# Dilated-neighbour removal: a table of unrolled rounds per block, and a new order of the work beside them

### What is the reference?

```python
def _dilate_pattern(adj_bool, mask_b):          # T_DIL = 10, K_DIL = 2
    N = adj_bool.shape[0]
    def step(carry, n):
        row = jnp.take(carry, n, axis=0)
        nbi = row.astype(jnp.int32)
        num = jnp.sum(nbi)
        sf = jnp.where(num > T_DIL, (num + K_DIL - 1) // K_DIL, 1)
        rank = jnp.cumsum(nbi)
        rm = row & (rank % sf == 0)
        valid = (mask_b[n] != 0) & (num > 1)
        rm = jnp.where(valid, rm, False)
        keep = ~rm
        carry = carry.at[n].set(row & keep)
        carry = carry.at[:, n].set(carry[:, n] & keep)
        return (carry, None)
    out, _ = jax.lax.scan(step, adj_bool, jnp.arange(N))
    return out

def _dilate(adj, mask):
    keep = jax.vmap(_dilate_pattern)(adj > 0, mask)
    return adj * keep.astype(adj.dtype)

def _sage(x, adj, Wr, Wx, b, mf):
    ...
```

### Which lines change?

`FAST_ROUNDS` becomes a table with one number of rounds per block: 2, 4, 4, 3, 3, 4, 4, 3 in place of eight times 4. The work beside the rounds moves to a function `beside(nb, j)`; what has no round of its own in a short block follows that block's last round. All far codes of the block before (`second`, `third`) come in step 0, and ScalarE's `distances` of these groups come first; `current` of each group and `far_counts` of the first two come a step later than before, so that `current` of `third` and `far_counts` of `second` stand behind the matmul of the flag's sum. In blocks with fewer than four rounds both halves of the next block's codes are made in step 1.

```diff
--- before.py
+++ after.py
@@ -20,7 +20,7 @@
 BN_EPS = 1e-5
 NORM_EPS = 1e-12
 DENSE_ROW = 10.0
-FAST_ROUNDS = 4
+FAST_ROUNDS = (2, 4, 4, 3, 3, 4, 4, 3)
 INT16 = 1024.0
 
 
@@ -488,7 +488,7 @@
 def removal_phase(nc, z, A, K):
 
     B, N, NB = z.B, z.N, z.NB
-    R, SLOW, RING, TF = FAST_ROUNDS, P, 3, 5
+    SLOW, RING, TF = P, 3, 5
     T8 = K["T8"]
     SPLIT = 4
     by_vector = [4, 3, 2, 1] + [0] * (NB - 4)
@@ -547,6 +547,12 @@
         def beyond_counts(nb):
             return pl[:, 16 + nb, :]
 
+        def rounds_up_to(nb, k):
+            return sum(FAST_ROUNDS[:nb]) + k + 1
+
+        def few(nb):
+            return FAST_ROUNDS[nb] < 4
+
         def wide(nb):
             return 2 * P if nb < NB - 1 else P
 
@@ -662,6 +668,39 @@
                                 mm = add(pk[:, h, b:b + 1], hit[:, b, h * P:(h + 1) * P], K["ones16"][:, 0:1])
                     mm.then_inc(done, 1)
 
+                def beside(nb, j):
+
+                    prev, more = nb - 1, nb < NB - 1
+                    if j == 0:
+                        if more:
+                            near_counts(nb)
+                            row_counts(nb + 1)
+                        if nb + 2 < SPLIT:
+                            row_counts_beyond(nb + 2)
+                        if nb == 0:
+                            codes(1, 0)
+                            codes(1, 1)
+                        if nb > 0:
+                            far_codes(prev, second)
+                            far_codes(prev, third)
+                    if j == 1:
+                        if more and nb > 0:
+                            codes(nb + 1, 0)
+                            if few(nb):
+                                codes(nb + 1, 1)
+                        if nb > 0:
+                            current(prev, first)
+                    if j == 2:
+                        if more and not few(nb):
+                            codes(nb + 1, 1)
+                        if nb > 0:
+                            current(prev, second)
+                            far_counts(prev, first)
+                    if j == 3:
+                        if nb > 0:
+                            current(prev, third)
+                            far_counts(prev, second)
+
                 pe.wait_ge(pl_clear, 1)
                 row_counts_beyond(0)
                 row_counts(0)
@@ -673,32 +712,14 @@
                     prev = nb - 1
                     more = nb < NB - 1
                     spans = range(2) if more else range(1)
-                    for k in range(R):
-                        lost(nb, spans if k == R - 1 else range(1), par_ready, hit_ready, nb * R + k + 1, lost_ready)
-                        if k == 0:
-                            if more:
-                                near_counts(nb)
-                                row_counts(nb + 1)
-                            if nb + 2 < SPLIT:
-                                row_counts_beyond(nb + 2)
-                            if nb > 0:
-                                far_codes(prev, second)
-                                current(prev, first)
-                        if k == 1:
-                            if more:
-                                codes(nb + 1, 0)
-                            if nb > 0:
-                                far_codes(prev, third)
-                                current(prev, second)
-                                far_counts(prev, first)
-                        if k == 2:
-                            if more:
-                                codes(nb + 1, 1)
-                            if nb > 0:
-                                current(prev, third)
-                                far_counts(prev, second)
+                    for k in range(FAST_ROUNDS[nb]):
+                        final_round = k == FAST_ROUNDS[nb] - 1
+                        lost(nb, spans if final_round else range(1), par_ready, hit_ready, rounds_up_to(nb, k), lost_ready)
+                        for j in range(k, 3 if final_round else k + 1):
+                            beside(nb, j)
                     pe.wait_ge(moved_ready, nb + 1)
                     add(pk[0:1, 2, :], K["ones16"][:, 0:1], moved[:]).then_inc(flag_sum, 1)
+                    beside(nb, 3)
                     if nb > 0:
                         far_counts(prev, third)
                     if more:
@@ -770,15 +791,17 @@
                     more = nb < NB - 1
                     if nb > 0:
                         distances(prev, second)
-                        current(prev, first)
+                        distances(prev, third)
                     if more:
                         codes(nb + 1, 0)
+                        if few(nb):
+                            codes(nb + 1, 1)
                     if nb > 0:
-                        distances(prev, third)
-                        current(prev, second)
-                    if more:
+                        current(prev, first)
+                    if more and not few(nb):
                         codes(nb + 1, 1)
                     if nb > 0:
+                        current(prev, second)
                         current(prev, third)
                     if more:
                         distances(nb, first)
@@ -900,17 +923,18 @@
                         v.tensor_scalar(beyond[(nb + 1) % 2][:], beyond_counts(nb + 1), -4096.0, None, ALU.add).then_inc(bias_ready, 1)
                     dve.drain()
                     limits(nb)
-                    for k in range(R):
-                        if k == R - 1:
+                    for k in range(FAST_ROUNDS[nb]):
+                        final_round = k == FAST_ROUNDS[nb] - 1
+                        if final_round:
                             v.tensor_copy(kprev, pk[:, 0, :])
-                        parameters(pk[:, 0, :] if k else None, par_ready, k == R - 1)
-                        hits(nb, wide(nb) if k == R - 1 else P, hit_ready)
+                        parameters(pk[:, 0, :] if k else None, par_ready, final_round)
+                        hits(nb, wide(nb) if final_round else P, hit_ready)
                         if nb > 0 and k < 3:
                             staying(prev, (first, second, third)[k])
-                        if k == R - 1 and more:
+                        if final_round and more:
                             candidates(nb + 1, 0)
                             candidates(nb + 1, 1)
-                        dve.wait_ge(lost_ready, nb * R + k + 1)
+                        dve.wait_ge(lost_ready, rounds_up_to(nb, k))
                     v.tensor_tensor(moved[:], pk[:, 0, :], kprev, ALU.not_equal).then_inc(moved_ready, 1)
                     far_parameters(nb, False)
                     go = dve.value_load(flag_bits, min_val=0, max_val=FLAG_MAX)
```

### Where does the old version spend its time?

How to read it: one execution, slowest core, us unless ns; L and a number is a source line. 1 busy time by engine, 2 the same in 40 slices (tenths; PEclk the granted TensorE clock), 3 DMA queues, 4 the chain that set the end, 5 groups by cost and what they waited for, 6 DMA issues and landing times. The chain is left out here.

```text
span 1309.4 us, 28755 instructions
## 1 busy us (share of the span) xinstructions
PE 1174.6 (90%) x10649; PEld 1013.2 (77%) x10665; DVE 801.0 (61%) x2849; ACT 588.6 (45%) x1533; POOL 114.8 (9%) x129
## 2 busy tenths in 40 slices
PE   4999687986699889998989999899998899998998
PEld 4999665654487777787879999699998599996554
DVE  5998577767456666556535354444545466666983
ACT  4878365666635544545222433413334432232441
POOL 3442000000000000000000000031323010110000
PEclk9999898887799999999999999999999899999999
DMA  8967011110354655644317575145665336452921
GB/s 320 326 258 284 8 25 31 29 24 13 134 192 186 232 226 226 241 178 190 133 49 274 213 304 193 49 157 216 272 245 223 129 130 251 182 211 104 407 85 49
DMA packets 105521, 229.05 MB, mean 175 GB/s; under 512 B 34528, under 2 KB 53152, under 8 KB 105376
## 3 DMA queue, kind: packets, MB, share of 16 engines
q1 hardware_dynamic: 104656, 227.07, 47.1%
q10 hardware_dynamic: 720, 0.07, 0.0%
HBM read 185.70 MB, written 37.75 MB: 171 GB/s over the span
## 5 line engine op out<-in xcount | busy, mean ns | idle before, releaser
L1421 PE MATMUL lay_acc<-lay_z,k_otheradj 128*128 128x128 f32 x1024 | 118.4, 277 | 0.0
L1421 PEld LDWEIGHTS lay_acc<-lay_z,k_otheradj 128*128 128x128 f32 x1024 | 117.2, 194 | 0.0
L1421 PE MATMUL lay_acc<-lay_z,k_keepadj 128*128 128x128 f32 x1024 | 117.0, 275 | 0.0
L1421 PEld LDWEIGHTS lay_acc<-lay_z,k_keepadj 128*128 128x128 f32 x1024 | 115.6, 192 | 0.0
L1469 ACT ACTIVATE lay_junk<-lay_o 128x128 bf16<-128x128 f32 x128 | 37.7, 295 | 125.0 <-DVEq L1558 124.8
L1152 ACT ACTIVATE fuse_dist<-fuse_prank,k_kb 128x512 f16<-128x512 f32 (+2 forms) x96 | 55.3, 576 | 76.4 <-PE fuse_prank L1043 73.1
L1535 DVE TENSOR_TENSOR lay_o<-lay_ring,k_vec 128x512 f32<-128x512 f32 x32 | 22.1, 692 | 105.1 <-PE lay_ring L1414 105.1
L1515 POOL TENSOR_TENSOR lay_bl<-k_vec,k_mask 128x256 f32<-128x256 f32 x32 | 21.2, 662 | 615.4 <-DVEq L1548 611.6
L1043 PE MATMUL fuse_prank<-k_fore,k_T 128*128 128x128 fp8e5 (+3 forms) x416 | 63.8, 293 | 10.8 <-PEq L140 7.6
L333 PE MATMUL att_acc<-att_rhs,att_adjT 128*128 128x130 f32 x512 | 59.9, 280 | 14.1 <-POOLq L285 12.3
L333 PEld LDWEIGHTS att_acc<-att_rhs,att_adjT 128*128 128x128 f32 x512 | 59.2, 196 | 14.6 <-POOLq L285 12.4
(11 more groups left out here) (293 smaller groups left out, 2662.9 us busy)
## 6 DMA issues: line engine op xcount, KB each, us to landing
k_keepadj<-in_adj_cols SPq DMA_DIRECT2D x28, 1024.0 KB, 9.3
k_keepadj<-keptT SPq DMA_DIRECT2D x12, 2048.0 KB, 11.1
k_otheradj<-keptT SPq DMA_DIRECT2D x12, 2048.0 KB, 11.0
att_adjT<-in_adj_cols SPq DMA_DIRECT2D x16, 1024.0 KB, 8.4
k_otheradj<-in_adj_cols SPq DMA_DIRECT2D x16, 1024.0 KB, 10.0
keptT<-k_keepadj SPq DMA_DIRECT2D x16, 1024.0 KB, 4.5
keptT<-k_otheradj SPq DMA_DIRECT2D x16, 1024.0 KB, 4.1
lay_rowf<-in_adj_rows SPq DMA_DIRECT2D x32, 512.0 KB, 14.6
```

The lines of the kernel that those rows point to most:

```text
L1421: mm = t.matmul(acc[i % 2][k][:, ib % HB, :], adjT[i % 2][:, jb, ib * P:(ib + 1) * P], zz[i % 2][:, jb, :], start=(jb == 0), stop=(jb == N ...
```

### What were the times without the change?

| | us |
|---|---|
| time before, median of 3 runs (lowest, highest) | 1316.06 (1312.14, 1316.32) |
| the profiled execution | 1311.1 |
| its span in the profile | 1309.4 |
| busy in the span: TensorE, VectorE, ScalarE | 1174.6, 801.0, 588.6 |
| first to last round of the removal (first and last `ev`) | 160.3 to 331.0 |

### Faster or slower?

Faster: a run takes 1.3% less time than it did.

| | us |
|---|---|
| before, median (lowest, highest) | 1316.19 (1312.14, 1317.25) |
| after, median (lowest, highest) | 1297.19 (1295.96, 1300.16) |
| ratio, 95% interval | 0.9865 [0.9838, 0.9891] |
| span of the profiled execution, before and after | 1309.4 and 1295.5 |
| `ev` instructions, one per round, before and after | 32 and 27 |

The kernel is 17.8 us faster by the ratio, with an interval from 14.3 to 21.3 us. Twenty-seven rounds ran, just those of the table, so no flag started a loop.

The account below looks back on a forecast made before the run. No engine is full; waits between VectorE and ScalarE bound each block. Rounds (10.5 us) and earlier distances (10 us) sum to 20.5 us, less a 3.5 us tail: 17 us saved, 1299 us, between 1289 and 1310.

Parts of the forecast that it names:

- The removed rounds: Removal: five of 32 rounds go, at 2.68 us each worth up to 13.4 us; 10.5 us counted as gained.
- tail: Blocks 4 to 6: own columns and counts put behind the flag delay the next block's sums, costing 3.5 us in all.
- ScalarE's idle time of 28.8 us: At each block's end ScalarE waits for VectorE's parameters, 28.8 us in eight waits; the 20.5 us of gains stay below it.
- The waits for distances: VectorE's waits in two forms of `staying`, 9.7 and 6.7 us; moving distances forward gains 10 of 16.4 us.
- The short blocks: Block 0 gives 3 of its 5.4 us, as codes become exposed; the three others about 2.5 us each, 7.5 together.
- The risk that a block needs more rounds than the table gives it: Any block: one flag starts 128 further rounds, at least 343 us, time about 1640 us; slower had chance 0.07.

### Why was the prediction right, and where its sum was not?

The forecast was 1299 us, 17 us less than before; measured were 1297.19 us, and 17.8 us less by the ratio. The forecast's mechanism, that VectorE and ScalarE wait for each other and that the new order takes such waits away, holds. But it added two parts that do not add, and that its total came so near is in part luck: several of its terms were off, and their errors cancelled.

**The removed rounds and the new order were counted apart, 10.5 and 10 us less a tail of 3.5 us.** That is the step that does not hold. With the table alone the kernel took 1312.26 us, ratio 0.9998 [0.9983, 1.0013]: five rounds went, and no gain could be resolved. With the new order alone, four rounds in every block, it was 0.9944, 7.4 us faster. With both it was 0.9865, 17.8 us faster. The main cause of the gain is therefore the pair: dividing the last two ratios gives the table 10.4 us on top of the new order, uncertain by about 4 us, against 0.3 us without it. Blocks 3 and 4 show it: the table alone took 0.5 us off them, the order alone 3.4 us, both together 7.1 us. ScalarE gets the far distances and the next block's codes ahead of the own columns, and a short block's last round then finds its inputs. In the old order a block with three rounds waited for just these: in block 3 VectorE waited 1.97 us for the last distances and 3.31 us for the codes, and the block took 25.17 us in place of 25.33 us. To have TensorE's list make these codes earlier, without the rest of the order, left 2.15 us of that wait, since ScalarE takes its work in a fixed list; the kernel's gain of 1.7 us there is not clear of nothing (ratio 0.9987 [0.9973, 1.0001]).

That the 10.4 us match the 10.5 us counted for the rounds is no proof of that count. By the traces the table shortens block 0 by 5.1 us on top of the order, but 3.5 us of this only undo what the order alone had cost that block; in blocks 3 and 4 it gives 3.7 us, and in block 7 it gives 1.3 us, which undo most of the 1.5 us that the order alone had cost there.

One other cause was not separated. TensorE, whose busy time is close to full in these blocks (19.7 of the 21.4 us of block 3 after the change), had a mean granted clock of 0.91 and 0.87 in blocks 3 and 4 with the table alone and of 0.97 and 0.92 with both; for nearly the same matmuls it was busy 41.9 us and 37.7 us there. How much of the gain of these blocks came with the higher clock, and whether the order brought it, stays open.

**ScalarE's idle time of 28.8 us as the room for the gain.** This held. It fell to 10.0 us while ScalarE's busy time stayed (588.6 and 588.9 us over the whole kernel). With 46 small operations put ahead of ScalarE's own-column passes, some 9 us of busy time, the kernel before took about 3 us longer and the changed one 8.4 us; blocks 3 and 4 grew by nothing and by 5.9 us. Of the 5.9 us, 2.9 us lie in the stretches with the additional work, so that ScalarE sets the pace at the end of these blocks now; the other 3.0 us lie ahead of it, where TensorE ran at a lower granted clock. ScalarE's timeline of the changed kernel at the end of block 3, and the start of block 4 on VectorE:

```profile
246.51 0.90 ACT L781 ACTIVATE k_T<-rem_ring,rem_minus 128x768 fp8e5<-128x768 f32 x1 [0.18 <-issue]
247.59 0.90 ACT L781 ACTIVATE k_T<-rem_ring,rem_minus 128x768 fp8e5<-128x768 f32 x1 [0.18 <-issue]
248.73 0.40 ACT L769 ACTIVATE rem_dist<-rem_cand,rem_shift 128x128 f16<-128x128 f16 x1 [0.24 <-issue]
```

```profile
249.15 0.17 DVE L919 TENSOR_TENSOR rem_w<-rem_pl,rem_w 128x8 f32<-128x8 f32 x1 [1.86 <-PEq L726]
```

ScalarE goes from one own-column pass to the next and on to the distances of the next block with gaps of 0.2 us, and VectorE's next block waits 1.86 us for counts that TensorE can make only behind these passes.

**The waits for distances.** Of 16.4 us the forecast counted 10 as gained; they fell to 4.9 us, by 11.5 us. With the last block's form of the wait, which grew, it is 8.6 us, from 18.9 to 10.3 us.

**The tail, 3.5 us, laid to the place behind the flag.** The ends of blocks 3 to 6, from the comparison to the next counts, grew from 10.7 to 15.8 us, by 5.1 us, and 4.3 us of that lie in blocks 3 and 4, which have a round less, where the forecast had blocks 4 to 6. Its cause was named wrongly. With the same work put ahead of the flag's sum the kernel took 1296.91 us, no less within the uncertainty, and in block 3 the wait appeared at the flag in place of the counts. With the new order and four rounds in every block, the work stood behind the flag too, and the four ends took 11.3 us. What holds the ends of blocks 3 and 4 is the backlog of ScalarE's own-column passes, which a short block no longer hides behind a fourth round; the rows above show it.

**The short blocks.** The forecast had 3 us for block 0 and 7.5 us for blocks 3, 4 and 7. Block 0 gave 1.6 us: two rounds of 2.7 us went, but its last round waits for codes that TensorE makes between the two rounds that are left. VectorE's timeline of the changed kernel in block 0 has

```profile
170.76 0.43 DVE L882 TENSOR_SCALAR rem_final<-rem_cand 128x1024 bf16<-128x1024 f16 x1 [3.28 <-ACT rem_cand L752]
...
172.92 0.43 DVE L882 TENSOR_SCALAR rem_final<-rem_cand 128x1024 bf16<-128x1024 f16 x1 [1.40 <-ACT rem_cand L752]
```

and 4.68 us of the removed 5.4 us come back as these waits. Block 7 gave nothing (16.61 us against 16.47 us): its rounds end 3.8 us earlier, but ScalarE has its last own columns and a normalisation of 3.18 us to do before it starts the final distances, and VectorE waits 4.94 us. ScalarE's rows there, then VectorE's:

```profile
318.69 0.47 ACT L781 ACTIVATE k_T<-rem_ring,rem_minus 128x256 fp8e5<-128x256 f32 x1 [0.18 <-issue]
319.43 3.18 ACT L122 ACTIVATE k_h<-k_X,rem_n_stat 128x128 f32<-128x128 f32 x8 [0.26 <-issue]
322.52 3.40 ACT L769 ACTIVATE rem_dist<-rem_cand,rem_shift 128x128 f16<-128x128 f16 x7
```

```profile
322.96 0.35 DVE L905 SCALAR_TENSOR_TENSOR k_T<-rem_dist,k_kd,k_T 128x128 fp8e5<-128x128 f16 x1 [4.94 <-ACTq L774]
```

Blocks 3 and 4 gave 7.1 us, more than the 5 us counted for their rounds, because the order and the round both act there.

**The risk that a block needs more rounds than the table gives it** did not come true: 27 rounds ran, and none of the 128-round loops, which the forecast had priced at 343 us.

### What carries over to other kernels?

When an engine's work is cut, ask first what the freed time will wait for: five rounds fewer of VectorE's chain gave 0.3 us, nothing that could be resolved, while ScalarE's list had the needed results behind others, and 10.4 us once they stood ahead. The gains of two changes to engines that hand work to and fro need not add; price the second one with the first in place. To see which engine sets the pace, add a known load to it in both kernels and compare block by block, in the stretch where the load stands: some 9 us of ScalarE work cost about 3 us before and 8.4 us after, but in the two blocks that differed only 2.9 of 5.9 us lay where the load was.

### What did the runs show of the hardware?

TensorE's granted clock bears on block 0. The kernel before made the first half of block 1's codes at half the clock and the second at nearly the full clock; the changed kernel makes both, one after the other, at half the clock nearly to their end. The windows of the kernel before (from:to, us, then busy us of PE, PEld, DVE, ACT and POOL, then the granted clock as a share of full speed):

```profile
164.60:167.50 2.90, 2.90 (x33) 2.40 (x33) 2.17 (x16) 0.00 (x0) 0.00 (x0) 0.50 0.00 0
167.50:169.30 1.80, 1.80 (x36) 1.56 (x34) 1.16 (x12) 1.57 (x4) 0.00 (x0) 0.91 0.02 5
```

and the same view of the kernel after:

```profile
164.60:168.00 3.40, 3.40 (x73) 3.03 (x71) 2.59 (x18) 0.00 (x0) 0.00 (x0) 0.50 0.03 5
168.00:170.50 2.50, 2.50 (x19) 2.00 (x17) 0.00 (x0) 1.34 (x4) 0.00 (x0) 0.50 0.01 3
```

The level of 0.50 is 1.2 GHz, where full speed is 2.4 GHz. TensorE's timeline of the kernel before gives the price, from one graph's codes to the next:

```profile
165.21 0.53 PE L590 MATMUL rem_ring<-k_back,k_T 128*128 128x256 fp8e5 x2
...
165.85 0.53 PE L590 MATMUL rem_ring<-k_back,k_T 128*128 128x256 fp8e5 x2
...
168.14 0.33 PE L590 MATMUL rem_ring<-k_back,k_T 128*128 128x256 fp8e5 x2
...
168.47 0.33 PE L590 MATMUL rem_ring<-k_back,k_T 128*128 128x256 fp8e5 x2
```

One graph took 0.64 us at the lower level and 0.33 us at the higher, so the four graphs of the second half cost, by an estimate from these rows, up to 1.2 us more after the change, in a block whose two removed rounds were worth 5.4 us. In both kernels TensorE stood idle ahead of block 0's first sums, for 5.52 us before (up to 160.50 us) and for 5.26 us after (up to 163.13 us). Ahead of the rise the kernel before did the sums of two rounds, the row counts and four graphs' codes, and the changed kernel the sums of one round, the row counts and seven graphs' codes. The Trainium skill says in "TensorE: Matmul & The Clock Gate", "Part 1: The HAM clock gate", that the default state is throttled and activity releases the throttle; the 0.50 that stands behind the idle time in both kernels agrees with it. What decided the moment of the rise was not tried.

One thing about reading the traces: the removal began at 147.3 us in the profile of the kernel before and at 150.0 us in that of the kernel after, although nothing ahead of it was changed. So the spans differ by 13.9 us where the removal itself is 15.7 us shorter; block lengths are the safer comparison.
